# The 23 dynamic loads of the expert tiles, issued in the expert block instead of at the end of the attention block

**Trace summary.** The page is one execution under the profiler, slowest core; times in us unless marked ns, Lnnn a source line. Parts: engine busy times, 40 slices in busy tenths (PEclk is TensorE's granted clock), DMA queues, the critical chain, the costliest instruction groups (busy, mean ns, idle before and its releaser), DMA issues. The chain is left out here.

```text
span 1335.5 us, 22419 instructions
## 1 busy us (share of the span) xinstructions
PE 1096.7 (82%) x6440; PEld 761.7 (57%) x6440; DVE 691.8 (52%) x2472; ACT 630.2 (47%) x1801; POOL 415.4 (31%) x610
## 2 busy tenths in 40 slices
PE   3579898994199990799948999999993499999994
PEld 1468788883066550244336777777772266666662
DVE  5799987762034435788634647455542023333223
ACT  5145546461055320698836676676762133222221
POOL 4274455542100232333245344344342100000032
PEclk9989999997599995599968999999997699999998
DMA  9970000041442113411000000000023601222013
GB/s 315 286 185 1 1 17 1 17 189 36 137 202 95 52 62 112 186 61 59 13 0 1 1 2 17 1 11 8 2 111 134 255 2 71 119 101 90 13 48 126
DMA packets 44713, 104.88 MB, mean 79 GB/s; under 512 B 3456, under 2 KB 38080, under 8 KB 41920
## 3 DMA queue, kind: packets, MB, share of 16 engines
q1 hardware_dynamic: 40864, 93.33, 20.3%
q0 software_dynamic: 3744, 10.24, 2.2%
HBM read 67.03 MB, written 32.33 MB: 74 GB/s over the span
## 5 line engine op out<-in xcount | busy, mean ns | idle before, releaser
L1341 PE MATMUL bank<-ring,e_xsT 128*128 x552 | 263.3, 600 | 1.3 <-ACT e_xsT L1382 1.0
L703 ACT ACTIVATE a_p<-a_p,a_nmax 128x128 f32<-128x128 f32 (+1 forms) x384 | 170.0, 444 | 152.6 <-DVE a_nmax L1057 152.3
L855 POOL TENSOR_TENSOR a_p<-a_p,a_rinv 128x256 f32<-128x256 f32 x192 | 155.6, 832 | 221.7 <-DVE a_rinv L1065 221.5
L1415 DVE TENSOR_TENSOR e_hid<-e_up,bank 128x256 f32<-128x256 f32 x138 | 58.0, 421 | 283.6 <-ACT e_up L1389 232.0
L1389 ACT ACTIVATE e_up<-bank 128x256 f32<-128x256 f32 x138 | 53.0, 384 | 267.9 <-PE bank L1341 267.8
L1315 POOL DMA_INDIRECT ys<-rows,e_home x46 | 44.2, 960 | 354.7 <-DVE rows L1424 354.1
L1341 PEld LDWEIGHTS bank<-ring,e_xsT 128*128 128x128 f32 x552 | 105.3, 192 | 77.4 <-issue 70.8
L538 PE MATMUL bank<-a_yb,whi_qkv 128*128 128x256 f32 x640 | 138.0, 312 | 9.7 <-POOL wlo L296 6.8
L1057 DVE CUSTOM_DVE_ANT_0 a_p<-bank,con 128x128 f32<-128x128 f32 (+1 forms) x384 | 115.7, 352 | 52.5 <-issue 52.0
L1360 PE MATMUL bank<-ring,e_hidT 128*128 x552 | 141.7, 380 | 0.0
L538 PEld LDWEIGHTS bank<-a_yb,whi_qkv 128*128 128x128 f32 x640 | 105.5, 199 | 34.7 <-issue 30.7
(11 more groups left out here) (195 smaller groups left out, 1985.7 us busy)
## 6 DMA issues: line engine op xcount, KB each, us to landing
ring<-wm SPq DMA_DIRECT2D x6, 6144.0 KB, 18.3
xs<-g_zero SPq DMA_DIRECT2D x2, 9252.0 KB, 64.9
wraw<-wa SPq DMA_DIRECT2D x10, 1024.0 KB, 11.7
rows<-xs SPq DMA_DIRECT2D x46, 128.5 KB, 2.0
k_rep<-ctx_rep SPq DMA_DIRECT2D x4, 1024.0 KB, 5.1
ring<-ys SPq DMA_DIRECT2D x16, 256.0 KB, 5.6
x_xslot<-x_xq SPq DMA_DIRECT2D x16, 256.0 KB, 2.6
keys<-k_part SPq DMA_DIRECT2D x4, 512.0 KB, 2.6
```

The costliest lines, as they stand in the source:

```text
L703: nc.scalar.activation(p, p, ACT.Exp, scale=-1.0, bias=nmax[u % 3][:, k:k + 1], accum_out=total[u % 3][:, k:k + 1]).then_inc(expd, 1)
L855: nc.gpsimd.tensor_tensor(p, p, r[:, :, k:k + 1].to_broadcast([P, 2, n]), ALU.mult).then_inc(p_ok, 1)
L1341: mm = nc.tensor.matmul(psH[s % 2][:], xsT[:, t, k, :], ring[:, bass.ds(w, 2 * CF)], start=(k == 0), stop=(k == KB - 1))
L1415: nc.vector.tensor_tensor(hid[s % 2], up[s % 2], psH[s % 2][:, CF:2 * CF], ALU.mult).then_inc(hid_ok, 1)
```

**Timings so far.**

| what | value |
|---|---|
| time, median of 3 runs | 1337.82 us (1333.6 to 1339.33) |
| the profiled execution's own time, and its span | 1338.05 us, 1335.5 us |
| TensorE matmul busy, share of the span | 1096.7 us, 82% |
| TensorE busy and granted clock, 320.00 to 361.50 us | 1.42 us, 0.50 |
| the same, 361.50 to 366.00 us | 3.90 us, 0.50 |
| the same, 366.00 to 371.00 us | 5.00 us, 0.85 |
| the same, 371.00 to 400.00 us | 29.00 us, 1.00 |
| the same, 1018.00 to 1052.50 us | 0.16 us, 0.50 |
| the same, 1062.00 to 1100.00 us | 38.00 us, 1.00 |
| issues of the first weight chunks (line 450) | at 284.8 and 993.1 us |
| landing of a weight load, the longest | 22.7 us |

**Task.**

```python
x = x + graph_mix(ctx, layernorm(x))
x = x + ffn0(layernorm(x))            # attention, then moe: F = 512, silu
x = x + cross_attention(layernorm(x), ctx, ctx)
x = x + ffn1(layernorm(x))            # attention, then moe: F = 1024, relu

def moe(x, gate_w, w1, w3, w2):       # of ffn0
    topv, topi = jax.lax.top_k(xt @ gate_w, 2)
    probs = jax.nn.softmax(topv, axis=-1)
    ...
    for e in range(E):
        h = jax.nn.silu(xt @ w1[e]) * (xt @ w3[e])
        out = out + w[:, e:e + 1] * (h @ w2[e])
```

**Patch.** The loop of 23 register loads and DMA issues leaves the sync engine's program of the attention block and becomes the first thing in its program of the expert block. The semaphore that told the sync engine that `src` was written is gone, as the block's end now lies between. The wait for the scatters stays, and the first two register loads stand ahead of it. In the first layer the fetch of keys and, in both, the load of the second weight chunk come behind the 23 issues, and the preparation of keys moves from steps 6, 10, ..., 34 to steps 12, 16, ..., 40. (`acc` and `row_in` are names for `g["rows"]` and `g["row_in"]`.)

```diff
@@ front_phase, sync engine
             sp.dma_start(g["ring"][:, 0:CHUNK_W], g["wm_in"][lay.n][0]).then_inc(g["ring_loaded"][lay.n], 16)
 
-            sp.wait_ge(src_ok, 1)
-            sp.wait_ge(sent, NB * 2 * TS * 16)
-            for t in range(NSLOT):
-                r = sp.value_load(g["src"][0:1, t:t + 1], min_val=0, max_val=(NXS - 1) * P)
-                sp.dma_start(g["rows"][:, t, :], g["xs_dram"][lay.n][bass.ds(r, P), :]).then_inc(g["row_in"][t], 16)
             if lay.n == 0:
                 sp.wait_ge(g["filled"][1], 16)
@@ front_phase, VectorE, slots()
-                nc.vector.tensor_scalar(g["src"], tile_row, float(P), None, ALU.mult).then_inc(src_ok, 1)
+                nc.vector.tensor_scalar(g["src"], tile_row, float(P), None, ALU.mult)
@@ expert_phase
-    KEYS_AT = [6 + 4 * n for n in range(2 * NB)]
+    KEYS_AT = [12 + 4 * n for n in range(2 * NB)]
 
     with nc.Block() as block:
         @block.sync
         def _(sp):
+            first = [sp.value_load(g["src"][0:1, t:t + 1], min_val=0, max_val=(NXS - 1) * P) for t in range(2)]
+            sp.wait_ge(g["sent"][lay.n], NB * 2 * TS * 16)
+            for t in range(NSLOT):
+                r = first[t] if t < 2 else sp.value_load(g["src"][0:1, t:t + 1], min_val=0, max_val=(NXS - 1) * P)
+                sp.dma_start(acc[:, t, :], g["xs_dram"][lay.n][bass.ds(r, P), :]).then_inc(row_in[t], 16)
             if lay.n == 0:
                 fetch_keys(sp, 0)
                 fetch_keys(sp, 1)
```

More of the change, by code:

```diff
@@ L396, in front_phase @@
     tail = sem(f"{tag}_tail")
-    src_ok = sem(f"{tag}_src_ok")
     exp_ok = sem(f"{tag}_exp_ok")
```

**Outcome.** Change in run time: -3.2%.

The changed kernel takes 1294.08 us (median of 4 runs, 1291.5 to 1294.65) against 1337.15 us (4 runs, 1333.6 to 1339.33): a ratio of 0.9677, with a 95% interval of 0.9651 to 0.9702. The profiled execution took 1293.74 us and has a span of 1291.6 us, against 1335.5 us before.

The account below looks back on a forecast made before the run. The sync engine's row loads were taken to bound the kernel where the change acts; gains of 24.9 us (first layer) and 23.3 us (second) gave 1337.8 - 48.2 = 1289.6 us, predicted as 1290 us, between 1283 and 1301.

Parts of the forecast that it names:

- the row issues and not TensorE bound these two places: Start of each layer's expert block: 23 row issues on one queue, 25.04 us in the first layer, hold back TensorE's first transpose.
- rows stay ahead of the steps: Expert block: an issue costs 1.09 us, a step 3.02 us, so the row loads keep ahead of TensorE.
- the load of the second weight chunk may come some 25 us later: Expert block: the second chunk of weights, issued some 25 us into the block, has 23 steps, 69 us, to arrive.
- TensorE would start as cold as before and no colder: From the first transposes on, TensorE runs gapless as before, with the same cold start.
- The feared stay at the lower level through the first chunk: Strongest slow case: starved first steps hold TensorE's clock low for 23 steps, 69 us a layer; chance of slower 0.02.
- the boundary between the blocks costs 4.5 us in the first layer and 0.4 us in the second: Attention to expert block: lengths read after the old row issues; the first layer's 4.5 us was counted from the last scatter.
- the register loads of the second layer pass while the scatters land: Second layer: after the 0.4 us boundary the first issue waits only for the scatter's landing, until 1026.5 to 1027 us.
- The 1.8 us that the forecast took for two register loads and an issue: First layer, after the boundary: about 1.8 us, then a landing of 2.0 us, put the first transpose near 336.7 us.

**Why the prediction was right, and where it was 4 us off.**

The forecast was 1290 us; 1294.08 us was measured.

The main cause of the gain is that 22 of the 23 row issues of each layer, some 23 us, now run beside steps of TensorE, which before stood still until the last one. This is shown by making TensorE wait for all 23 tiles and leaving the rest of the change as it is: the expert blocks still began early, the first transposes came 24.2 and 24.5 us later, and the kernel took 1337.58 us against 1338.02 us of the kernel before beside it. With the change in the first layer alone the kernel took 1315.77 us, half of the gain.

- That the row issues and not TensorE bound these two places: right. The idle time of TensorE before the first transpose fell from 39.44 to 17.25 us in the first layer.
- That rows stay ahead of the steps: right. An issue costs 24.26 / 23 = 1.05 us, a step 3.02 us, and TensorE is busy for 28.70 of 28.70 us from 351.30 us on.
- That the load of the second weight chunk may come some 25 us later: right, by the same steps without a gap.
- That TensorE would start as cold as before and no colder: right. The granted clock is 0.50 and then 0.77 in the first 9.5 us, then 1.00; before it was 0.50, 0.85 and 1.00, and the stretch from the first transpose to the first load of results took 142.8 us against 142.5. The feared stay at the lower level through the first chunk, which would have ended near 1429 us, did not come.
- That the boundary between the blocks costs 4.5 us in the first layer and 0.4 us in the second, counted from GpSimd's last scatter instruction: this step failed. Those lengths were read behind the sync engine's last row issue, from a trace in which GpSimd had long been done. Now GpSimd comes last, and the block began 7.33 and 3.08 us after the recorded end of its last scatter. The forecast left out the drain, the instruction that ends GpSimd's program of a block: it ended 3.12 and 2.80 us after that recorded end, 0.70 us after the scatter had landed. From the drain's end on the boundary took 4.22 and 0.27 us, near the forecast lengths.
- That the register loads of the second layer pass while the scatters land: this failed with it. They came behind the boundary, the first row issue 1.28 us after it. The 1.8 us that the forecast took for two register loads and an issue in the first layer, without a row for it, were 1.53 us (338.10 to 339.63).

From the last scatter to the first transpose the forecast had 8.34 us (336.7 - 328.36) and 4.97 us (1029.3 - 1024.33); measured were 11.05 and 6.46 us. The misses, 2.7 and 1.5 us, bring the gain of 48.2 us down to 44.0, and the span fell by 43.9.

The trace of the kernel before already held the drain. In its second layer the drain ran for 6.65 us, from 1020.70 to 1027.35 us, while the forecast had GpSimd stop at 1024.33:

```profile
L434 POOLq DRAIN  x1: 6653/6653/6653, 1020.7 to 1020.7; - x1
```

The chain of waits of the changed kernel at the second boundary (start us, length us, what) shows what follows the boundary in single file: two register loads by the sync engine (line 1277), the issue, the landing, the transpose:

```profile
1005.44 0.29 SPq L1277
...
1006.05 0.27 SPq L1277
...
1006.76 2.06 DMA rows<-xs
1008.82 0.04 issue
1008.87 0.70 PE bank L1326 x2
```

The scatter instruction is recorded with 0.96 us, but its data land 2.7 to 3.1 us after its issue in the second layer. The Trainium skill, page Perfetto Trace Analysis, section "DMA Instruction — SWDGE (GPSIMD)", states that the recorded end of such an instruction is the end of writing descriptors and not of moving data; the trace agrees that it is not the end of moving data, by those two numbers. In five traces the drain ended 0.70 us after the landing of the last scatter at all ten ends of an attention block, with landings 2.1 to 3.1 us after the recorded end; so a boundary at which GpSimd comes last is to be counted from the landing. A wait for the landing, added at the end of GpSimd's program, did not come for nothing: the drain then began only behind the landing and took 1.37 us, and the block began 0.85 us later, counted from the landing. What inside the drain takes that time is open.

The forecast put no price on the later steps for the keys. They are worth 5 to 6 us: with the keys at their old steps the kernel took 1300.03 us, as the fetch of keys now queues behind the 23 row issues, ScalarE waited 5.7 us for it, and TensorE stood for 5.34 us and came back at a granted clock of 0.69.

**What to carry to other kernels.**

A loop of dynamic loads at the end of a block costs its whole issue time, 23 x 1.05 to 1.09 us here, when the next block needs only the first of them; issue it in the block that consumes it and check that one issue is shorter than one step. Then look at what else stood first in that queue: here the key work was moved six steps back, which was worth 5 to 6 us; fewer steps were not tried. And price a boundary between blocks by the engine that will come last after the change, not by the one that came last before; for GpSimd with scatters in flight that is the end of its drain, here 0.70 us after the last landing, and not the recorded end of its last instruction.

**What was not expected of the hardware.**

The same block boundary of the second layer took 0.43 us after the sync engine's last issue and 3.1 to 3.9 us after GpSimd's last scatter instruction, as GpSimd's drain ended 0.70 us after that scatter had landed. A stall of TensorE of only 5.34 us was followed by a granted clock of 0.69 over 5 us, where a kernel without the stall had 1.00.
